# A transformer layer on eight cores: the last attention unit and the second half's closing chain divided by query tiles

**Profile.** The page is one execution under the profiler, slowest core; times in us unless marked ns, Lnnn a source line. Parts: engine busy times, 40 slices in busy tenths (PEclk is TensorE's granted clock), DMA queues, the critical chain, the costliest instruction groups (busy, mean ns, idle before and its releaser), DMA issues.

```text
span 87.5 us, 2223 instructions; the slowest of 8 cores (86.4 to 87.5 us)
## 1 busy us (share of the span) xinstructions
PE 76.6 (88%) x611; PEld 38.9 (44%) x613; DVE 57.9 (66%) x130; ACT 57.1 (65%) x118; POOL 11.0 (13%) x37
## 2 busy tenths in 40 slices
PE   2979799899978999999999999999899999869900
PEld 1335353333323444454444444446444657757700
DVE  4104969999979979999999999751230135734570
ACT  2307667312438779599696996976899944965910
POOL 6400004920010100101001010010400000003200
PEclk9999999999999999999999999999999999999995
DMA  0989037877102103003021000000000000000022
GB/s 1 224 214 296 15 42 114 117 134 112 24 7 43 23 0 52 18 2 60 0 50 19 2 0 4 13 0 0 6 0 7 0 0 0 0 0 0 7 60 60
DMA packets 4295, 3.78 MB, mean 43 GB/s; under 512 B 572, under 2 KB 3772, under 8 KB 4284
## 3 DMA queue, kind: packets, MB, share of 16 engines
q1 hardware_dynamic: 4140, 3.37, 19.3%
q10 hardware_dynamic: 144, 0.26, 1.4%
HBM read 1.64 MB, written 0.26 MB: 22 GB/s over the span
## 4 chain that ended last, share of the span: by engine, by line
PE 66%; DVE 10%; issue 9%; ACT 6%; DMA 5%; DVEq 1%; POOL 0%; ACTq 0%; POOLq 0%
PE ps_o L338 19%; PE ps_a L301 13%; PE ps_b L320 9%; DVE neg_max L655 7%; DMA first<-first_in 5%; PE ps_m L363 3%; PE ps_b L397 2%; PE ps_b L257 2%; PE ps_a L411 2%; PE ps_b L403 2%; ACT L595 1%; ACT L593 1%; PE ps_a L378 1%; PE ps_a L267 1%; PE ps_m L352 1%
## 5 line engine op out<-in xcount | busy, mean ns | idle before, releaser
L655 DVE TENSOR_REDUCE neg_max<-ps_a 128x1 f32<-128x512 f32 x64 | 40.2, 684 | 3.3 <-PE ps_a L301 3.1
L537 ACT ACTIVATE probs<-ps_b 128x512 f32<-128x512 f32 x60 | 32.9, 598 | 8.7 <-PE ps_b L320 7.9
L301 PE MATMUL ps_a<-k_stack,q_stack 64*128 64x512 bf16 x64 | 21.3, 381 | 1.2 <-DVE neg_max L655 0.3
L320 PE MATMUL ps_b<-q_stack,k_stack 64*128 64x256 bf16 x120 | 19.8, 270 | 0.2
L338 PE MATMUL ps_o<-probs,v_ones 128*32 128x256 f32 x256 | 17.1, 384 | 0.0
L301 PEld LDWEIGHTS ps_a<-k_stack,q_stack 64*128 64x128 bf16 x64 | 5.8, 93 | 13.2 <-issue 12.3
L338 PEld LDWEIGHTS ps_o<-probs,v_ones 128*32 128x32 f32 x256 | 7.3, 109 | 6.0 <-issue 3.6
L320 PEld LDWEIGHTS ps_b<-q_stack,k_stack 64*128 64x128 bf16 x120 | 6.9, 94 | 4.3 <-issue 2.7
L796 POOL CAST max_parts<-neg_max 128x8 bf16<-128x8 f32 x7 | 1.3, 192 | 36.1 <-DVE neg_max L655 36.1
L250 PE MATMUL ps_a<-warm 128*128 128x512 bf16 x8 | 3.6, 628 | 1.6 <-DVE warm L611 1.6
L250 PE MATMUL ps_b<-warm 128*128 128x512 bf16 x14 | 4.9, 387 | 0.0
(11 more groups left out here) (113 smaller groups left out, 89.6 us busy)
## 6 DMA issues: line engine op xcount, KB each, us to landing
q_stack<-q_parts SPq DMA_DIRECT2D x14, 64.0 KB, 2.7
k_stack<-k_parts SPq DMA_DIRECT2D x6, 128.0 KB, 3.8
w_int<-ffn_in SPq DMA_DIRECT2D x1, 576.0 KB, 7.0
pick<-pick_in SPq DMA_DIRECT2D x1, 384.0 KB, 5.8
later<-later_in SPq DMA_DIRECT2D x1, 256.5 KB, 6.1
xT<-xT_in ACTq DMA_DIRECT2D x1, 256.0 KB, 4.2
out<-result SPq DMA_DIRECT2D x2, 128.0 KB, 1.8
first<-first_in SPq DMA_DIRECT2D x1, 129.5 KB, 4.4
```

Source lines behind the costliest of these rows:

```text
L301: pe.matmul(ps_a[:, n % BANKS, :], q_stack[rows, half, g, j // 2, P * t:P * (t + 1)], k_stack[rows, p, :], start=True, stop=True).then_inc ...
L320: last = pe.matmul(b_bank(m)[:, HALF * i:HALF * (i + 1)], k_stack[rows, p, k0:k0 + P], q_stack[rows, half, g, j // 2, :], start=True, stop ...
L537: act.activation(probs[:, u % 2, kp, j, :], b_bank(m), ACT.Exp, scale=SCORE_SCALE).then_inc(exp_done, 1)
L655: dve.tensor_reduce(neg_max[:, u % 2, j % 2, at:at + 1], ps_a[:, n % BANKS, :], AX.X, ALU.max, negate=True).then_inc(a_reduced, 1)
```

**Old kernel.**

- time, median of 3 runs (lowest to highest): 88.82 us (88.75 to 89.78)
- the profiled execution's own time: 89.06 us
- span of its slowest core (all eight): 87.5 us (86.4 to 87.5)
- busy: PE, DVE, ACT, POOL: 76.6, 57.9, 57.1, 11.0 us
- chain that ended last: PE, DVE, issue, ACT, DMA: 66%, 10%, 9%, 6%, 5% of the span

**Reference program.**

```python
def _layernorm(x, axis=-1, eps=1e-05):
    m = jnp.mean(x, axis=axis, keepdims=True)
    v = jnp.var(x, axis=axis, keepdims=True)
    return (x - m) / jnp.sqrt(v + eps)
...
    def _L0_attn_ref(q, k, v, in_w, qkv_bias, out_w, out_b):   # q = k = v = x, 16 heads of 8
        qkv = q @ in_w.T + qkv_bias
        qp, kp, vp = jnp.split(qkv, 3, axis=-1)
        qh, kh, vh = (to_heads(qp), to_heads(kp), to_heads(vp))
        scores = jnp.einsum('bhsd,bhtd->bhst', qh, kh) / scaling
        weights = jax.nn.softmax(scores, axis=-1)
        out = jnp.einsum('bhst,bhtd->bhsd', weights, vh)
        out = out.transpose(0, 2, 1, 3).reshape(B, S, D)
        return out @ out_w.T + out_b
    def _L0_ffn_ref(x, w_gate, w_up, w_down):                  # int32 weights / 127, hidden 384
        gate = jnp.einsum('bsd,hd->bsh', x, wg)
        up = jnp.einsum('bsd,hd->bsh', x, wu)
        h = jax.nn.silu(gate) * up
        return jnp.einsum('bsh,dh->bsd', h, wd)
    x = _layernorm(x + attention(x))                           # x: 8 x 512 x 128, fp32
    x = _layernorm(x + ffn(x))
```

**Modification.** Half 0's residual is no longer a PE product of the transposed input: DVE adds rows of the input (a new load of 192 KB, with the bias added on POOL) to the projection and keeps the sum in SBUF. In the last unit each transposed score tile holds one tile of 128 queries against all 512 keys instead of 256 keys against 256 queries, so that tile 0's values can be weighed before tile 1's exponentials are done. From there half 1's chain goes tile by tile: its gates, ups, Silu and products are 128 x 384 for one tile of queries, in place of 128 x 256 for one third of the hidden units. DVE takes over ACT's late copies out of PSUM (the shift of the last unit, the outputs of units 5 and 6, half 0's turned rows), ACT keeps half 1's turned rows. The inverse roots of all normalizations but half 1's last go to POOL, those of half 1's last stay a root on ACT and a reciprocal on DVE; half 0's last normalization moves from ACT to DVE. Half 1's output is stored in two transfers. One warming product goes.

```diff
+A_BANKS = {WIDE_FROM + 3: 1, WIDE_FROM + 4: 2}
...
+        y1 = (ps_a[:, 0, 0:P], ps_a[:, 0, P:2 * P]), (ps_a[:, 0, 0:P], ps_a[:, 1, 0:P])
+        y2 = (ps_o[:, 0:P], ps_o[:, P:2 * P]), y1[1]
+        ffn_banks = ps_a[:, 2, :], ps_b[:, 2, :], ps_b[:, 1, :]
+        gate_banks, up_banks = (ps_b[:, 0, :], ps_b[:, 2, :]), (ps_b[:, 1, :], ps_a[:, 2, :])
...
+            if m in A_BANKS:
+                return ps_a[:, A_BANKS[m], :]
+            return ps_b[:, (m if m < WIDE_FROM + BANKS else m - WIDE_FROM - BANKS - len(A_BANKS)) % BANKS, :]
...
+            sp.wait_ge(result_made, NT)
+            sp.dma_start(out_rows[0], result[:, 0, :, :]).then_inc(stored, 16)
+            for t in range(NT):
+                sp.wait_ge(last_result_made, t + 1)
+                sp.dma_start(out_rows[1][:, t, :], result[:, 1, t, :]).then_inc(stored, 16)
...
+                else:
+                    t = kp
+                    for kt in range(KT):
+                        last = pe.matmul(b_bank(m)[:, P * kt:P * (kt + 1)], k_stack[rows, p, P * kt:P * (kt + 1)],
+                                         q_stack[rows, half, g, j // 2, P * t:P * (t + 1)], start=True, stop=True)
...
+            def weigh_last(t):
+                half, g = place(UNITS - 1)
+                pe.wait_ge(exp_done, TILES * (UNITS - 1) + J * (t + 1))
+                pe.wait_ge(*((last_kept, t) if t else (o_kept, UNITS - 1)))
+                for kt in range(KT):
+                    for j in range(J):
+                        last = pe.matmul(ps_o[OROWS * j:OROWS * (j + 1), 0:P], v_ones[:, g, kt, j, :],
+                                         probs[:, (UNITS - 1) % 2, t, j, P * kt:P * (kt + 1)],
+                                         start=(kt == 0), stop=(kt == KT - 1))
+                last.then_inc(pv_done, 1)
...
+            def turn_last(t, free):
+                pe.wait_ge(last_kept, t + 1)
+                pe.wait_ge(*free)
+                pe.transpose(ps_m[:, t * P:(t + 1) * P], o_raw[:, (UNITS - 1) % 2, t * P:(t + 1) * P], ident
+                             ).then_inc(o_turned, 1)
...
+            def residual_in(t, free):
                 pe.wait_ge(x_bias_added, 1)
                 pe.wait_ge(*free)
...
+            def last_gate(t, c, *free):
...
+                pe.matmul(gate_banks[t][:, P * c:P * (c + 1)], w_ffn[:, 0, c * P:(c + 1) * P],
+                          x1T[:, 1, P * t:P * (t + 1)], start=True, stop=True).then_inc(last_gates, 1)
...
+            score_b(48)
+            score_b(49)
+            project_out()
+            turn_shift(UNITS - 1, (o_rows_made, 5))
+            score_b(50)
+            score_b(51)
+            score_b(52)
+            weigh_values(5, 2)
+            weigh_values(5, 3)
+            score_b(53)
+            score_b(54)
+            score_b(55)
+            residual_in(0, (y1_added, NT))
+            turn_outputs(5, (shift_kept, UNITS - 1))
+            weigh_values(6, 0)
+            weigh_values(6, 1)
+            score_b(56)
+            score_b(57)
+            score_b(58)
+            weigh_values(6, 2)
+            weigh_values(6, 3)
+            score_b(59)
+            turn_x1((o_rows_made, 6))
+            score_b(60)
+            score_b(61)
+            weigh_last(0)
+            score_b(62)
+            score_b(63)
+            turn_outputs(6, (x1T_kept, 1))
+            gate(0, (exp_done, WIDE_FROM + 5))
+            up(0)
+            turn_last(0, (o_rows_made, 7))
+            weigh_last(1)
+            turn_last_rows(0)
+            residual_in(1, (exp_done, WIDE_FROM + 4))
+            gate(1, (exp_done, UNITS * TILES - 2))
+            turn_last(1, (rows_kept, 2))
+            project_last(0)
+            up(1)
+            turn_last_rows(1)
+            gate(2, (exp_done, UNITS * TILES))
+            x1_in(0)
+            project_last(1)
+            up(2)
             for c in range(C - 1):
+                down(0, c)
+            last_x1_in(0)
+            turn_last_x1(0, (rows_kept, 3))
+            down(0, C - 1)
+            x1_in(1)
             for c in range(C):
+                down(1, c)
+            last_gate(0, 0, (exp_done, UNITS * TILES - 1))
+            last_gate(0, 1)
+            turn_last_x1(1, (x1T_kept, 2))
+            last_gate(0, 2)
             for c in range(C):
+                last_up(0, c, (hidden_done, 3))
+            for c in range(C):
+                last_gate(1, c, (hidden_done, 2))
+            for c in range(C):
+                last_up(1, c, (hidden_done, 1))
+            for c in range(C):
+                down_last(0, c)
+            last_x1_in(1)
+            for c in range(C):
+                down_last(1, c)
...
             act.activation(primer[:, 0:1], eps[:, 0:1], ACT.Silu)
-            gate_silu(0, 0)
-            gate_silu(0, 1)
+            for c in range(C):
+                gate_silu(c)
+            for t in range(NT):
+                keep_x1T(t)
+            for t in range(NT):
+                last_gate_silu(t)
             act.activation(primer[:, 1:2], eps[:, 0:1], ACT.Sqrt)
-            deviation(norm1, mv1, std1)
-            act.activation(primer[:, 2:3], eps[:, 0:1], ACT.Silu)
-            gate_silu(0, 2)
-            keep_x1T(1)
-            for c in range(C):
-                gate_silu(1, c)
-            act.activation(primer[:, 3:4], eps[:, 0:1], ACT.Sqrt)
-            act.wait_ge(down_made, 1)
-            act.wait_ge(minus_mean_made, 2)
             for t in range(NT):
-                last = act.activation(result[:, 0, t, :], y2[0][t], ACT.Identity, bias=minus_mean[:, t:t + 1],
-                                      scale=norm2[3][:, 0, t:t + 1])
-            last.then_inc(result_made, 1)
-            deviation(norm2, mv2, std2)
+                act.wait_ge(mv2, NT + t + 1)
+                act.activation(norm2[3][:, 1, t:t + 1], norm2[1][:, 1, t, 1:2], ACT.Sqrt, bias=eps[:, 0:1]).then_inc(std2, 1)
...
+            def add_rows(t):
+                dve.wait_ge(out_made, 1)
+                dve.wait_ge(rows_biased, 1)
+                dve.tensor_tensor(y1_sum[:, t, :], y1[0][t], x_rows_biased[:, t, :], ALU.add).then_inc(y1_added, 1)
...
+            def normalize(half, t, dst, y, norm, rstd_ready, done):
+                _, mean_var, rstd, _ = norm
+                dve.wait_ge(rstd_ready, NT * half + t + 1)
+                dve.tensor_scalar(dst[:, half, t, :], y, mean_var[:, half, t, 0:1],
+                                  rstd[:, half, t:t + 1], ALU.subtract, ALU.mult).then_inc(done, 1)
...
             def keep_last(t):
-                dve.wait_ge(pv_done, 2 * UNITS)
+                dve.wait_ge(pv_done, 2 * UNITS - 1 + t)
                 dve.wait_ge(o_turned, UNITS - 2)
...
+            keep_shift(UNITS - 1)
             for t in range(NT):
+                add_rows(t)
+            dve.wait_ge(y1_added, 1)
+            statistics(0, 0, y1_sum[:, 0, :], norm1, stats1)
+            keep_outputs(5)
+            dve.wait_ge(y1_added, 2)
+            statistics(0, 1, y1_sum[:, 1, :], norm1, stats1)
             for t in range(NT):
+                aggregate(0, t, norm1, stats1, mv1)
+            sums_inverse(5)
+            normalize(0, 0, x1, y1_sum[:, 0, :], norm1, rstd1, x1_made)
+            finish_heads(5)
+            normalize(0, 1, x1, y1_sum[:, 1, :], norm1, rstd1, x1_made)
+            keep_outputs(6)
+            keep_x1T()
+            keep_last(0)
+            sums_inverse(6)
+            finish_heads(6)
+            last_sums_inverse(0)
+            finish_last(0)
+            keep_last(1)
+            keep_rows(0)
+            hidden_product(0)
+            last_sums_inverse(1)
+            finish_last(1)
+            dve.wait_ge(out_made, 2)
+            statistics(1, 0, y1[1][0], norm1, stats1)
+            aggregate(1, 0, norm1, stats1, mv1)
+            keep_rows(1)
+            hidden_product(1)
+            dve.wait_ge(out_made, 3)
+            statistics(1, 1, y1[1][1], norm1, stats1)
+            aggregate(1, 1, norm1, stats1, mv1)
+            normalize(1, 0, x1, y1[1][0], norm1, rstd1, x1_made)
+            hidden_product(2)
+            normalize(1, 1, x1, y1[1][1], norm1, rstd1, x1_made)
+            dve.wait_ge(down_made, 1)
+            for t in range(NT):
+                statistics(0, t, y2[0][t], norm2, stats2)
+            aggregate(0, 0, norm2, stats2, mv2)
+            last_product(0)
+            aggregate(0, 1, norm2, stats2, mv2)
+            last_product(1)
+            normalize(0, 0, result, y2[0][0], norm2, rstd2, result_made)
+            dve.wait_ge(last_down, 1)
+            statistics(1, 0, y2[1][0], norm2, stats2)
+            normalize(0, 1, result, y2[0][1], norm2, rstd2, result_made)
+            aggregate(1, 0, norm2, stats2, mv2)
+            dve.wait_ge(last_down, 2)
+            statistics(1, 1, y2[1][1], norm2, stats2)
+            aggregate(1, 1, norm2, stats2, mv2)
+            for t in range(NT):
+                inverse(t)
```

(122 more changed lines are left out.)

207 lines of the change are left out of this document (88 added, 119 removed).

**Forecast.** DVE's row maxima set the pace to about 57 us, then one chain of small steps. From the last weighing on, the terms sum to 1.6 us less, with earlier work taken as equal: 87.2 us, range 85.9 to 88.7.

**After the run.** Run time went down by 3.3%.

The changed kernel takes 86.3 us (median of 4 runs, 85.57 to 86.73) against 88.88 us for the kernel before in the same comparison: a ratio of 0.967, 95% interval 0.963 to 0.971. It is faster by 2.6 us in the medians and by 3.3% in the ratio. The profiled execution took 86.41 us; its slowest core spans 84.8 us, before 87.5.

What follows compares the result with a forecast made beforehand.

Steps and rivals of the forecast that it cites:

- a chain shortened by steps of one tile: Half 1's closing steps after the last weighing: done tile by tile, about nine give back 0.2 us each, 1.8 us.
- The forecast chain: From the last weighing of values to the end: all terms summed, 1.6 us less than before.
- nine steps cut into tiles: Copy, transposes, projection, statistics, normalization, gates, products of half 1: 0.2 us gained each, 1.8 us.
- the first root's move from ACT to POOL: Half 1's first normalization: table loads of 1.28 us go, about 0.7 us gained; slower root costs 0.5 to 0.7 us.
- the table load back to Silu: On ACT after the first root: it held the third Silu until 77.18 us and the next gates, worth about 0.7 us.
- POOL's root: First normalization: 0.71 us plus an addition, against ACT's 0.28 plus a reciprocal; 0.5 to 0.7 us lost once.
- I take these as equal, within 0.8 us: Ahead of the last weighing: ACT's relief and PE's added work taken to cancel, within 0.8 us either way.
- relief of ACT: Ahead of the last weighing: ACT loses about 1.4 us of evacuations.
- more work on PE: Nearly full PE gets a gate, up-projection and more weight loads ahead of the last weighing, less half 0's residual products.
- The strongest way to lose: Last weighing waits for DVE's tile 0 chain, DVE's order delays tile 1: 90.6 us; slower by over 2% 0.09.

**Why the time fell, and by more than forecast.**

The direction was forecast, and so was the main mechanism, a chain shortened by steps of one tile; the gain was put at 1.6 us and came out at 2.6. Faster by over 2%, which is what happened, had been given a chance of 0.45, against 0.46 for within 2%.

**The main cause is the order by tiles in half 1's closing chain, which pays only with the root off ACT.** With the same instructions in the changed kernel, but each step (and each wait) for both tiles before the next began for either, the kernel took 89.35 us, 0.6% more than before the change, and the chain from the last weighing of values to the last normalization took 16.41 us instead of 12.66. That costs 3.75 us in the chain; 0.74 us come back ahead of it, since tile 0's weighing then no longer stands before the last scores. So the order by tiles is worth 3.0 us from the last row maximum to the last normalization, where the whole change gained 2.98 (27.54 to 24.56 us). The change's other parts, with this order by steps, give about nothing: the chain is 1.75 us longer than before the change, and the work ahead of it 1.7 us shorter. No run tried another order by steps, and none took apart what lengthens the chain there; a part of it is that PE waited 2.24 us for half 1's first normalized rows, where it had waited 0.89 before the change.

**The forecast chain, about 1.6 us shorter, came out 2.0 us shorter** (14.66 to 12.66 us), of which 0.52 us lies behind the last down product alone. The instructions shrank as forecast: the copy of the last output went from 0.49 us for a pair to 0.29 for a tile, a normalization from 0.73 to 0.41.

**The forecast sum treated its terms as independent, and they are not.** It counted 1.8 us for nine steps cut into tiles. For the first root's move from ACT to POOL it counted 0.7 us gained, by the table load back to Silu that goes away, against 0.5 to 0.7 lost, since POOL's root is slower. With the root's move alone put into the kernel before, the load's going gave 0.41 and POOL's root cost 0.48: nothing in sum, and a time of 89.24 us, 0.35% above the kernel before. With everything but the root's move, that is with the roots put back on ACT in the changed kernel, the time was 87.38 us and the chain 14.59 us, only 0.07 shorter than before the change: two loads of 1.28 us held the third Silu of half 0's feed-forward network 2 us longer, and the stretch from the first normalization to the last down product went from 5.24 to 7.31 us. So each part alone is worth next to nothing in the chain, and both together 2.0 us: moving the root is what lets the order by tiles pay. That the sum of the terms came near is in part luck.

The Trainium skill, in "ScalarE: Activation LUTs", section "What ACT_TABLE_LOAD costs", puts a switch of tables at 1283 ns for the load and some 1380 ns for draining. The trace agrees with the first figure (1.28 us) and shows no second one: with the roots back on ACT, the second Silu ended at 71.65 us, the load ran from 71.68 to 72.96, and the next instruction began at 72.97. The measurement decides: a switch cost 1.28 us and the first small instruction.

**The step that failed is "I take these as equal, within 0.8 us".** It spoke of the work ahead of the last weighing: relief of ACT against more work on PE. The last weighing ended 0.98 us earlier, counted from the last row maximum (12.88 to 11.90 us). The reasons were weighted wrongly as well. Relief of ACT by 1.4 us of late copies out of PSUM is worth 0.18 us in the stretch from the last row maximum to the last exponential: that much was lost when the copies went back to ACT in the changed kernel, and that much was gained when they alone left ACT in the kernel before, whose ACT had been busy for 9.85 of 11.67 us. Work taken off PE's path counts for more. Half 0's residual off PE is worth 0.42 us (with it put back the stretch took 10.99 us instead of 10.57), and in the run ordered by steps a weighing of 1.08 us moved behind the last scores shortened the stretch by 0.74, to 9.83 us.

Of the 1.10 us that the change takes off this stretch (11.67 to 10.57), 0.18 and 0.42 are so accounted for. Together they are as much as the last score came earlier: it ended 9.95 us behind the last row maximum before the change, and 9.35 after. The other 0.50 us lie behind the last score: the last exponential ended 1.72 us later before, 1.22 after, because ACT had less left to do. These are the last scores and, from the kernel before, the exponentials at their end; then the last scores of the kernel after, whose last two exponentials began at 67.83:

```profile
66.68 0.61 PE L320 MATMUL ps_b<-q_stack,k_stack 64*128 64x256 bf16 x6
67.40 0.38 PE L320 MATMUL ps_a<-q_stack,k_stack 64*128 64x256 bf16 x2
67.38 1.62 ACT L537 ACTIVATE probs<-ps_b 128x512 f32<-128x512 f32 x3
68.83 0.67 ACT L537 ACTIVATE probs<-ps_a 128x512 f32<-128x512 f32 x1
```

```profile
67.29 0.41 PE L335 MATMUL ps_b<-q_stack,k_stack 64*128 64x128 bf16 x8
```

Before, the last four score tiles came in one go and ACT had most of four exponentials left when the last one was done; after, tile 0's weighing stands before the last two, and ACT had only these two left. Which part of PE's new order brings this was not tested alone, so that share is inferred.

PE's busy share shows none of this. Busy time in the stretch from the last maximum to the last exponential, slowest core, before and after the change (columns: PE busy with its instructions, weight loads, DVE, ACT, POOL, granted clock as a share of full speed, DMA share, GB/s):

```profile
57.83:69.50 11.67, 11.29 (x129) 5.72 (x121) 2.61 (x12) 9.85 (x21) 1.30 (x4) 1.00 0.01 2
```

```profile
58.35:68.92 10.57, 10.28 (x148) 6.25 (x143) 4.80 (x19) 8.84 (x17) 1.85 (x6) 1.00 0.01 3
```

PE is busy 97% of both, with the clock at its higher level, 2.4 GHz, and yet the second stretch is 1.1 us shorter, with 19 instructions more, many of them on half as many columns. The weight loads' share, 49% and then 59%, tells them apart. The Trainium skill says in "Perfetto Trace Analysis", section "Identifying the Most-Contended Engine", that the busy share of matrix products is no good measure of how near TensorE is to its peak, because pipelined instructions look smaller in the trace, and points to the share of the weight loads, beside the arithmetic done, instead. This trace agrees in so far as the busy share, 97% twice, did not tell the two apart and the weight loads' share did.

**Not forecast:** from the last normalization to the end of the span it takes 0.24 us less (2.18 to 1.94 us), with half 1's output now stored as two tiles; no run tried the two stores alone. Against all this, the slowest core reached its last row maximum 0.5 us later in the profiled execution after (58.35 and 57.83 us), which is why 3.2 us on every core became 2.7 in the span of the slowest.

The strongest way to lose that was named, PE and DVE holding each other up through their fixed orders so that 1.6 us are lost twice over, did not happen with this order (its price was put at 90.6 us; from the forecast's 87.2 us, twice 1.6 make 90.4). A loss of a related kind showed when the steps were grouped, at 89.35 us: there PE stood 2.24 us waiting for the first normalization.

**What to carry to other kernels.**

Here a closing chain of small dependent steps gained by being cut into two tiles only where the order on every engine let one tile's step run in the other's latency; the same cut instructions in step order made a longer chain than the uncut ones (16.41 and 14.66 us). Before crediting a move off a busy engine, ask which engine the next one waits for: putting a part back into the new kernel and putting it alone into the old one gives its worth in both orders, and where the two differ (0 and 1.9 us for the root here) the parts must be judged together. Where whole times scatter by a microsecond, as they did here, the stretches between the ends of stages, taken on every core, resolve hundredths.

**What the runs showed of the hardware.**

Most of the spread between cores arises ahead of the last row maximum, and part of it is TensorE's clock on single cores: in the kernel after, the cores reached that maximum between 57.01 and 58.35 us, and from there to the end of the span took 26.47 to 26.50 us on all eight. In that kernel the slowest core was granted half speed, 1.2 GHz, around 30 us; another core of the same execution, with the same work, kept 2.4 GHz. The slowest core, then the other (columns as in the busy times above):

```profile
26.00:28.00 2.00, 1.67 (x12) 0.65 (x9) 2.00 (x5) 1.96 (x4) 0.00 (x0) 1.00 0.32 66
28.00:30.00 2.00, 1.90 (x16) 0.87 (x19) 1.78 (x3) 1.22 (x3) 0.39 (x2) 0.66 0.01 4
30.00:32.00 2.00, 2.00 (x18) 0.65 (x10) 0.68 (x2) 0.65 (x2) 0.00 (x0) 0.50 0.00 0
```

```profile
26.00:28.00 2.00, 1.67 (x12) 0.70 (x11) 2.00 (x4) 1.96 (x4) 0.00 (x0) 1.00 0.32 64
28.00:30.00 2.00, 1.90 (x24) 0.79 (x23) 1.91 (x4) 1.35 (x3) 0.39 (x2) 1.00 0.03 6
30.00:32.00 2.00, 2.00 (x28) 0.90 (x30) 1.58 (x3) 1.55 (x4) 0.00 (x0) 1.00 0.00 0
```

Ahead of the fall PE had been busy 1.67 of 2 us at full clock, and the other core likewise, so these rows do not show what set the two apart. The core at half speed did 18 products in the two microseconds from 30 where the other did 28, and its last row maximum came 1.26 us later (58.35 and 57.09 us).

In the kernel with its closing chain ordered by step, one core's clock fell inside the closing chain, after 2 us with PE busy for 0.96; another core of the same execution, with PE idle for the whole of those 2 us, kept the higher level. That core, then the other:

```profile
74.00:76.00 2.00, 0.96 (x7) 0.83 (x8) 0.74 (x2) 0.27 (x2) 0.24 (x1) 1.00 0.00 0
76.00:78.00 2.00, 2.00 (x14) 2.00 (x13) 0.05 (x1) 0.16 (x1) 0.00 (x0) 0.63 0.00 0
```

```profile
74.00:76.00 2.00, 0.00 (x0) 0.00 (x0) 0.91 (x3) 0.00 (x0) 1.25 (x3) 1.00 0.00 0
76.00:78.00 2.00, 1.81 (x14) 1.69 (x15) 0.24 (x1) 0.43 (x2) 0.00 (x0) 1.00 0.00 0
```

On the core whose clock fell the stretch from the first normalization to the last down product took 1.63 us longer than on the other seven, which kept the higher clock in it. That PE's idle time brought the fall is not shown: the other seven had the same waits.
